# Three quarters of a step's side items ahead of its weighted sums

## The chip, the cores and the metric

The kernel runs on one core of a Trainium2 chip. The metric is the device time of one execution in microseconds; the kernel before has a median of 1729.86 us over three runs (1728.63 to 1734.99).

## The reference

Four layers work in turn on x, of shape (4, 1024, 128), each added to its input after a layer norm: attention with 16 heads of 8 and a distance bias, a feed-forward block, attention with a causal mask, and the same feed-forward block.

```python
x = x + attn_a(_layernorm(x), ...)   # scores/sqrt(8) - slope*|i-j|, softmax, @ v, output projection
x = x + ffn(_layernorm(x), ...)      # h = butterfly(x @ W_exp + b); gelu; butterfly; @ W_con + b
x = x + attn_b(_layernorm(x), ...)   # latent projections, rotary embedding, causal softmax, @ v
x = x + ffn(_layernorm(x), ...)
```

What matters here is one attention head group: `softmax(q @ k.T + bias) @ v`, for 4 batches, 1024 queries and 1024 keys, in float32.

## The kernel before

Attention is cut into units: layer, batch and a group of four heads, 32 units in all (0 to 15 are layer 0, 16 to 31 layer 1). A unit is cut into steps: 512 queries by 128 keys. A unit of layer 0 has 16 steps. A unit of layer 1, under the causal mask, has 12, of which those on the diagonal take fewer columns. There are 448 steps.

In step t TensorE makes the scores of step t+1 (`scores`, L487: two pairs of heads, and L470 where the block has diagonal matmuls for bias or mask), then a part of the side items (`early[t]`), then the weighted sums of step t (`weighted`, L509: exponentials times values, into bank 7 of PSUM), then the rest of the side items (`late[t]`). ScalarE takes the exponentials (`exps`, L647). The scores of a pair need the exponentials of the same pair one step before, since they share banks, and the weighted sums need both pairs' exponentials of their own step.

The softmax needs each row's maximum beforehand, so for a later unit the same scores are made once more in the other orientation. These are the side items of kind `piece` (L542 and diagonal matmuls at L470): 128 queries by up to 512 keys, for one head. VectorE reduces each to a maximum (L775, into MX in layer 0 and MXB in layer 1). A unit has 64 pieces in layer 0 and 48 in layer 1, some four for each step. Heads come in twos, `e` 0 and 1. Two more kinds belong to the same list: `out` (four transposes at L523 of the finished sums, read by VectorE at L788 and L791) and `rows` (one transpose of the maxima at L552, read at L782).

Every side item that uses PSUM has a number k and one of three banks, k mod 3 (`side_bank`, MAX_SLOTS = 3). TensorE waits before item k until the reader of item k-3 is done. Each engine goes through its items in order.

The order is fixed by a planner, `Plan.maxima`: it spreads a unit's pieces over its steps by cost, adds `out` and `rows` at given steps, and cuts each step's list in two, `early` and `late`. Everything else (norms, projections, feed-forward items, stores, loads) is appended to `late` by `begin` and `chunk`, behind what the cut left there.

Of the kernel before, what the change touches and what calls it, by code (L numbers as in the profile page):

```python
# [68 lines left out]
def build(nc, x, out, wqkv, bqk, bv, wout_a, bout, ident, halves, alibi_q, alibi_k, zeros, dist, mask,  # L69
# [3 lines left out]
    with ctx:  # L73
# [178 lines left out]
        class Plan:  # L252
# [68 lines left out]
            def maxima(self):  # L321
                stream, start = [], []
                for u, (layer, _, _) in enumerate(self.units):
                    start.append(len(stream))
                    stream += [(u, i) for i in range(len(self.kinds[layer][1]))]
                n = len(stream)
                start += [n, n + LEAD + 1]

                def pieces(first, end):
                    for p in range(first, end):  # L330
                        if p < n:
                            yield ("piece", *stream[p])
                        for u in range(len(self.units)):
                            if p == start[u + 1] + ROWS_LAG - 1:
                                yield ("rows", u)

                at = start[1] + LEAD
                self.early[-1] = list(pieces(0, at))
                for u, (layer, _, _) in enumerate(self.units):
                    weight = [(CH - lo) + LATENCY for _, _, lo in self.kinds[layer][0]]  # L340
                    end = min(start[u + 2] + LEAD, n + LEAD) if u + 2 < len(start) else n + LEAD
                    cost = [self.kinds[self.units[stream[p][0]][0]][1][stream[p][1]][4] + 64 if p < n else CH
                            for p in range(at, end)]
                    i, spent, done = 0, 0, 0
                    for s, w in enumerate(weight):
                        t = self.first[u] + s
                        done += w
                        begin = i
                        while i < len(cost) and (s + 1 == len(weight)
                                                 or spent + cost[i] / 2 < sum(cost) * done / sum(weight)):  # L350
                            spent += cost[i]
                            i += 1
                        items = list(pieces(at + begin, at + i))
                        if s == self.half(u) + 2:
                            items.append(("out", u, 0))
                        if u and s == 2:
                            items.append(("out", u - 1, 1))
                        cut = (len(items) + 1) // 2
                        self.early[t], self.late[t] = items[:cut], items[cut:]
                    at = end  # L360
                self.late[self.total].append(("out", len(self.units) - 1, 1))
# [547 lines left out]
        def attention_sp(sp):  # L909
# [10 lines left out]
            def side(k, item):  # L920
                if item[0] == "rows":
                    maxima(item[1])
                elif item[0] == "store":
                    stage, b, j = c = item[1]
                    sp.wait_ge(A.low_done, A.low[c, item[2]] + 1)
                    store(sp, stage + 1, b, j, item[2], (A.stored if stage == 0 else A.first_stored)[b])
                elif item[0] == "load":
                    u = item[1]
                    layer, b, _ = A.units[u]
                    if u >= G:  # L930
                        sp.wait_ge(A.exp_done, 2 * A.first[u - G + 1])
                    sp.wait_ge((A.stored if layer else A.first_stored)[b], 64)
                    load_unit(sp, u)
                elif item[0] == "fetch":
                    (fetch_rows, fetch_stages)[item[1]](sp)
                elif item[0] == "rotation":
                    A.wait_used(sp, "value", (-1, B - 1, NC - 1))
                    sp.dma_start(COS[:, :], cos).then_inc(rotation_in, 16)
                    sp.dma_start(SIN[:, :], sin).then_inc(rotation_in, 16)
                elif item[0] == "output":  # L940
                    layer, b, j = c = item[1]
                    A.wait_used(sp, "contract", c)
                    sp.dma_start(out[b:b + 1, j * CH:(j + 1) * CH, :].rearrange("a (t p) d -> p (a t) d", p=P),
                                 X[:, blocks(b, j), :]).then_inc(out_sem, 16)
# [213 lines left out]
```

## Time and profile before

| | |
|---|---|
| median of three runs | 1729.86 us |
| profiled execution | 1736.84 us |
| its span | 1735.0 us |
| TensorE busy | 1563.1 us, 90% |
| VectorE busy | 1220.5 us, 70% |
| ScalarE busy | 950.3 us, 55% |
| GpSimd busy | 247.6 us, 14% |
| granted TensorE clock, mean | 0.937 |

The profiled execution is one that the hardware profiler took beside the timed runs; its own time is 7 us above their median. Busy times are shares of the span. Matmuls overlap on TensorE (two heads' pieces use different rows of the array), so times of its rows don't add up. An engine that is idle costs something only where another waits for what it has not yet begun.

### The profile page before, as it was taken

The numbers are of one execution on the slowest core, as the hardware profiler recorded it, in microseconds if no ns is written. First come the engines' busy times: TensorE is split into PE (matmuls) and PEld (weight loads), VectorE is DVE, ScalarE is ACT, GpSimd is POOL, SyncE is SP. The second block draws the span as 40 slices with busy tenths as digits, with TensorE's granted clock in tenths as the row PEclk, the third lists the DMA queues.
The fourth block names the chain that finished last, engine by engine and source line by source line (L and its number), as shares of the span: only waits on it lengthen the run. The fifth ranks groups of instructions, "written<-read, shape, count | busy, mean of one in ns | idle before, by whom it ended". The sixth has DMA issues, their size and how long they took to land.

```text
span 1735.0 us, 31179 instructions
## 1 busy us (share of the span) xinstructions
PE 1563.1 (90%) x12796; PEld 773.0 (45%) x12796; DVE 1220.5 (70%) x2574; ACT 950.3 (55%) x1146; POOL 247.6 (14%) x282
## 2 busy tenths in 40 slices
PE   1293989999999999999999999999999999999996
PEld 1141444444444444444444444545555555555534
DVE  1292778886788877888868886677756766786731
ACT  1002645665566665566665667455555555556563
POOL 2901674601100001100011000110000000000001
PEclk7556989999999999999999999899999999999998
DMA  8321123211010000100001000011001010000000
GB/s 179 124 85 41 51 77 109 79 57 50 14 63 26 27 24 16 64 22 22 19 31 54 29 28 32 28 63 40 33 27 41 38 39 24 36 31 30 9 2 12
DMA packets 32285, 77.03 MB, mean 44 GB/s; under 512 B 4768, under 2 KB 16304, under 8 KB 27616
## 3 DMA queue, kind: packets, MB, share of 16 engines
q1 hardware_dynamic: 29360, 65.08, 11.0%
q0 software_dynamic: 2784, 9.96, 1.8%
q8 instruction: 101, 1.65, 0.4%
q14 instruction: 40, 0.33, 0.1%
HBM read 55.10 MB, written 20.01 MB: 43 GB/s over the span
## 4 chain that ended last, share of the span: by engine, by line
PE 68%; DVE 14%; SPq 6%; ACT 4%; issue 4%; DMA 2%; POOL 2%; DVEq 0%; ACTq 0%; POOLq 0%
PE PS L509 19%; PE PS L542 17%; PE PS L487 10%; PE PS L470 7%; DVE MX L775 6%; PE PS L523 4%; PE PS L598 4%; PE PS L604 4%; ACT WORK L647 3%; PE PS L614 2%; DVE MXB L775 2%; SPq L963 1%; DMA ks<-SPL 1%; SPq L954 1%; PE PS L517 1%
## 5 line engine op out<-in xcount | busy, mean ns | idle before, releaser
L647 ACT ACTIVATE WORK<-PS 128x1024 f32<-128x1024 f32 (+3 forms) x896 | 787.2, 932 | 617.1 <-PE PS L470 443.0
L775 DVE TENSOR_REDUCE MX<-PS 128x1 f32<-128x512 f32 x1024 | 645.1, 684 | 220.1 <-PE PS L470 133.5
L542 PE MATMUL PS<-KA,QA 50*128 50x512 f32 (+3 forms) x1792 | 586.3, 469 | 91.9 <-DMA QA<-no_max 56.4
L775 DVE TENSOR_REDUCE MXB<-PS 128x1 f32<-128x512 f32 (+3 forms) x768 | 387.7, 552 | 150.1 <-PE PS L470 93.9
L542 PEld LDWEIGHTS PS<-KA,QA 50*128 50x128 f32 x1792 | 262.1, 191 | 495.5 <-issue 255.6
L509 PE MATMUL PS<-WORK,V 128*9 128x512 f32 (+3 forms) x3584 | 437.2, 560 | 0.0
L487 PE MATMUL PS<-QA,KA 50*128 50x512 f32 (+3 forms) x1792 | 340.3, 423 | 43.8 <-DMA QA<-MT 26.2
L487 PEld LDWEIGHTS PS<-QA,KA 50*128 50x128 f32 x1792 | 165.3, 188 | 128.9 <-ACT WORK L647 52.4
L869 POOL TENSOR_TENSOR RS<-VE,HALF 128x4 f32<-128x4 f32 x32 | 32.6, 1020 | 1121.2 <-DVE VE L239 1121.1
L470 PE MATMUL PS<-MASK,HALVES 64*128 64x128 bf16 x2048 | 177.1, 223 | 0.0
L470 PE MATMUL PS<-DIST,HALVES 64*128 64x128 bf16 x2048 | 169.9, 227 | 0.0
L973 POOL TENSOR_TENSOR WORK<-WORK 128x256 f32<-128x256 f32 (+1 forms) x158 | 126.9, 828 | 20.5 <-DMA WORK<-in_up_w 17.8
L470 PEld LDWEIGHTS PS<-DIST,HALVES 64*128 64x128 bf16 x2048 | 81.1, 99 | 91.4 <-issue 72.0
L470 PEld LDWEIGHTS PS<-MASK,HALVES 64*128 64x128 bf16 x2048 | 87.5, 96 | 40.1 <-issue 19.4
L509 PEld LDWEIGHTS PS<-WORK,V 128*9 128x9 f32 x3584 | 53.2, 88 | 78.3 <-issue 49.1
L737 DVE TENSOR_TENSOR X<-PS,X 128x512 f32<-128x512 f32 x32 | 22.1, 690 | 70.7 <-PE PS L604 59.9
L598 PE MATMUL PS<-WORK,WUP 128*128 128x512 f32 x128 | 63.6, 643 | 1.1 <-issue 1.1
L604 PE MATMUL PS<-WDN,WORK 128*128 128x128 f32 x512 | 62.3, 281 | 1.3 <-ACT WORK L685 1.3
L604 PEld LDWEIGHTS PS<-WDN,WORK 128*128 128x128 f32 x512 | 60.0, 196 | 3.8 <-issue 2.3
L685 ACT ACTIVATE WORK<-PS,BUP 128x512 f32<-128x512 f32 x64 | 43.7, 687 | 16.5 <-PE PS L598 16.4
L669 ACT COPY WORK<-PS 128x512 f32<-128x512 f32 x26 | 15.2, 586 | 58.2 <-PE PS L523 58.1
L523 PE MATMUL PS<-ID,OT 128*128 128x128 f32 x256 | 42.8, 291 | 0.2 <-DVE MXB L775 0.2
(88 smaller groups left out, 680.0 us busy)
## 6 DMA issues: line engine op xcount, KB each, us to landing
QA<-qs SPq DMA_DIRECT2D x128, 128.0 KB
KA<-ks SPq DMA_DIRECT2D x64, 256.0 KB
qs<-SPL SPq DMA_DIRECT2D x16, 512.0 KB, 3.6
ks<-SPL SPq DMA_DIRECT2D x16, 512.0 KB, 6.8
WORK<-in_up_w POOLq DMA_DIRECT2D x9, 512.0 KB, 8.5
WORK<-in_down_w POOLq DMA_DIRECT2D x9, 512.0 KB, 4.3
X<-in_x SPq DMA_DIRECT2D x4, 512.0 KB, 16.2
QA<-MT SPq DMA_DIRECT2D x128, 8.0 KB, 1.8
```

The costliest lines, as they stand in the source:

```text
L470: return pe.matmul(to, HALVES[head_rows(e, HALF_ROWS), f, :], block[head_rows(e, HALF_ROWS), f, :], start=False, stop=f == 1)
L487: mm = pe.matmul(score_banks(n)[:, e, lo:CH], KA[rows, g, pair, kb * P:(kb + 1) * P], QA[rows, g, pair, qc * CH + lo:(qc + 1) * CH], start ...
L509: mm = pe.matmul(PS[32 * h:32 * h + VW, OT_BANK, lo:CH], V[:, b, kb, (g * HG + h) * VW:(g * HG + h + 1) * VW], PR[:, t % 2, 2 * pair + e, ...
L523: mm = pe.transpose(bank_[:, t * P:(t + 1) * P], src(t), ID[:, :])
L542: mm = pe.matmul(bank_[:, 0:width], QA[rows, g, pair, qt * P:(qt + 1) * P], KA[rows, g, pair, half * CH:half * CH + width], start=True, st ...
L598: mm = pe.matmul(bank_, WUP[:, n * P:(n + 1) * P], xt, start=True, stop=True)
L604: mm = pe.matmul(bank_[:, t * P:(t + 1) * P], Buffers.gel[j][:, n * CH + t * P:n * CH + (t + 1) * P], WDN[:, n, :], start=(n == 0), stop=( ...
L614: mm = pe.matmul(bank_, WB[:, 2 * item[2] + item[3], :], xt, start=True, stop=True)
L647: nc.scalar.activation(PR[:, t % 2, 2 * pair:2 * pair + 2, lo:CH], score_banks(n)[:, :, lo:CH], ACT.Exp).then_inc(A.exp_done, 1)
L685: s = nc.scalar.activation(Buffers.gel[j][:, n * CH:(n + 1) * CH], bank_, ACT.Gelu, bias=BUP[:, n:n + 1])
L775: nc.vector.tensor_reduce(to, bank_[:, 0:width], AX_X, ALU.max).then_inc(free, 1)
L973: nc.gpsimd.tensor_tensor(dst, a, b, f).then_inc(bfly, 1)
```

## The change

The cut of a step's list moves. With n items, `early` has (3n+3)//4 of them in place of (n+1)//2, rounded down: for 3, 4, 5 and 6 items 3, 3, 4 and 5 in place of 2, 2, 3 and 3.

```diff
@@ -355,7 +355,7 @@
                             items.append(("out", u, 0))
                         if u and s == 2:
                             items.append(("out", u - 1, 1))
-                        cut = (len(items) + 1) // 2
+                        cut = (3 * len(items) + 3) // 4
                         self.early[t], self.late[t] = items[:cut], items[cut:]
                     at = end
                 self.late[self.total].append(("out", len(self.units) - 1, 1))
```

The instructions of VectorE, ScalarE, GpSimd and SyncE stand in the same order as before. On TensorE the weighted sums (L509) stand behind more of the side items. First TensorE in a stretch of layer 1, before: L487 are a step's scores, L542 pieces, L470 the diagonal matmuls, L509 the weighted sums.

```order
 L487 MATMUL PS<-QA,KA 128x512 x4
 L470 MATMUL PS<-MASK,HALVES 128x128 x8
 L542 MATMUL PS<-KA,QA 128x512
 L470 MATMUL PS<-MASK,HALVES 128x128 x2
 L542 MATMUL PS<-KA,QA 128x128
 L470 MATMUL PS<-MASK,HALVES 128x128 x2
 L542 MATMUL PS<-KA,QA 128x128
 L470 MATMUL PS<-MASK,HALVES 128x128 x2
 L509 MATMUL PS<-WORK,V 9x512 x4
 L542 MATMUL PS<-KA,QA 128x256
 L470 MATMUL PS<-MASK,HALVES 128x128 x2
 L542 MATMUL PS<-KA,QA 128x256
```

Three pieces stand ahead of the sums, and three behind. The same place on TensorE with the change:

```order
 L542 MATMUL PS<-KA,QA 128x128
 L470 MATMUL PS<-MASK,HALVES 128x128 x2
 L542 MATMUL PS<-KA,QA 128x256
 L470 MATMUL PS<-MASK,HALVES 128x128 x2
 L542 MATMUL PS<-KA,QA 128x256
 L470 MATMUL PS<-MASK,HALVES 128x128 x2
 L509 MATMUL PS<-WORK,V 9x512 x4
 L542 MATMUL PS<-KA,QA 128x384
 L470 MATMUL PS<-MASK,HALVES 128x128 x2
 L487 MATMUL PS<-QA,KA 128x384 x4
```

The two pieces of 256 columns have gone ahead of the sums, so five stand there and one, of 384 columns, behind. In layer 0 a plain step before reads, on TensorE:

```order
 L509 MATMUL PS<-WORK,V 9x512 x4
 L542 MATMUL PS<-KA,QA 128x512 x2
 L487 MATMUL PS<-QA,KA 128x512 x4
 L470 MATMUL PS<-DIST,HALVES 128x128 x8
 L542 MATMUL PS<-KA,QA 128x512
 L470 MATMUL PS<-DIST,HALVES 128x128 x2
 L542 MATMUL PS<-KA,QA 128x512
 L470 MATMUL PS<-DIST,HALVES 128x128 x2
 L509 MATMUL PS<-WORK,V 9x512 x4
```

and with the change:

```order
 L509 MATMUL PS<-WORK,V 9x512 x4
 L542 MATMUL PS<-KA,QA 128x512
 L487 MATMUL PS<-QA,KA 128x512 x4
 L470 MATMUL PS<-DIST,HALVES 128x128 x8
 L542 MATMUL PS<-KA,QA 128x512
 L470 MATMUL PS<-DIST,HALVES 128x128 x2
 L542 MATMUL PS<-KA,QA 128x512
 L470 MATMUL PS<-DIST,HALVES 128x128 x2
 L542 MATMUL PS<-KA,QA 128x512
 L509 MATMUL PS<-WORK,V 9x512 x4
```

One piece is left between the sums and the next scores, and three stand between the scores and the next sums.

## Rows read from the trace of the kernel before

**Rows 1.** The page, busy times, and the chain by engine.
```profile
PE 1563.1 (90%) x12796; PEld 773.0 (45%) x12796; DVE 1220.5 (70%) x2574; ACT 950.3 (55%) x1146; POOL 247.6 (14%) x282
...
PE 68%; DVE 14%; SPq 6%; ACT 4%; issue 4%; DMA 2%; POOL 2%; DVEq 0%; ACTq 0%; POOLq 0%
```

**Rows 2.** Stretches: us, busy per engine (instructions), clock, DMA share, GB/s.
```profile
636.00:715.50 79.50, 75.46 (x519) 36.86 (x517) 56.95 (x125) 45.16 (x52) 8.11 (x7) 0.96 0.07 28
766.00:813.70 47.70, 47.19 (x394) 20.64 (x393) 41.55 (x73) 32.13 (x35) 0.00 (x0) 1.00 0.06 24
...
1493.94:1526.07 32.13, 31.24 (x331) 16.71 (x329) 25.30 (x56) 19.00 (x27) 0.00 (x0) 1.00 0.10 36
```

**Rows 3.** Waits in 1493.94 to 1526.07: total us, times, longest.
```profile
PEld PS L542 <- DVE MXB L775: 5.3, 10, 0.9
```

**Rows 4.** Timeline, layer 0: start, us, engine, line, operation, count [idle before <-releaser].
```profile
602.46 0.62 PE L509 MATMUL PS<-WORK,V 128*9 128x512 f32 x4
...
603.97 2.48 DVE L775 TENSOR_REDUCE MX<-PS 128x1 f32<-128x512 f32 x4 [0.32 <-PE PS L542]
...
604.24 0.96 PE L542 MATMUL PS<-KA,QA 50*128 50x512 f32 x2
604.71 0.18 PEld L542 LDWEIGHTS PS<-KA,QA 50*128 50x128 f32 x1 [0.52 <-DVE MX L775]
...
605.13 1.04 PE L509 MATMUL PS<-WORK,V 128*9 128x512 f32 x8
...
606.77 2.48 DVE L775 TENSOR_REDUCE MX<-PS 128x1 f32<-128x512 f32 x4 [0.32 <-PE PS L470]
...
607.95 1.05 PE L509 MATMUL PS<-WORK,V 128*9 128x512 f32 x8
```

**Rows 5.** Timeline, layer 0, a step with a third early piece and a turned output.
```profile
541.31 3.08 DVE L775 TENSOR_REDUCE MX<-PS 128x1 f32<-128x512 f32 x5 [0.33 <-PE PS L470]
...
541.84 1.32 PE L542 MATMUL PS<-KA,QA 50*128 50x512 f32 x3
...
542.65 0.18 PEld L542 LDWEIGHTS PS<-KA,QA 50*128 50x128 f32 x1 [0.41 <-DVE MX L775]
...
543.21 1.05 PE L509 MATMUL PS<-WORK,V 128*9 128x512 f32 x8
...
544.74 0.65 PE L523 MATMUL PS<-ID,OT 128*128 128x128 f32 x4
```

**Rows 6.** Timeline, layer 1, unit 26.
```profile
1495.72 0.47 PE L542 MATMUL PS<-KA,QA 50*128 50x512 f32 x1
...
1496.70 0.83 PE L509 MATMUL PS<-WORK,V 128*9 128x384 f32 x8
...
1498.05 0.33 PE L487 MATMUL PS<-QA,KA 50*128 50x128 f32 x1
...
1501.07 0.73 PE L487 MATMUL PS<-QA,KA 50*128 50x512 f32 x4
...
1503.60 0.51 PE L487 MATMUL PS<-QA,KA 50*128 50x512 f32 x2 [0.42 <-ACT WORK L647]
...
1504.33 1.49 DVE L775 TENSOR_REDUCE MXB<-PS 128x1 f32<-128x128 f32 x3 [0.78 <-PE PS L542]
...
1504.52 1.05 PE L509 MATMUL PS<-WORK,V 128*9 128x512 f32 x8
...
1505.82 0.49 PE L487 MATMUL PS<-QA,KA 50*128 50x512 f32 x2
...
1513.25 1.05 PE L509 MATMUL PS<-WORK,V 128*9 128x512 f32 x8
...
1514.86 0.40 PE L487 MATMUL PS<-QA,KA 50*128 50x384 f32 x1
...
1516.50 1.05 PE L509 MATMUL PS<-WORK,V 128*9 128x512 f32 x8
...
1517.91 0.36 PE L487 MATMUL PS<-QA,KA 50*128 50x256 f32 x2
```

## The prediction

> **What bounds the kernel now.** I read the page first, then stretches of one unit each, then the waits of such a stretch, then its timeline. The page puts TensorE busy for 90% and VectorE for 70% of the span, and the chain of waits runs 68% over TensorE and 14% over VectorE [rows 1]. That mix is neither one engine's limit: the two pass a small buffer to and fro. Side items use three PSUM banks in turn, so item k may be written only when the reader of item k-3 is done. In the plain units TensorE's clock is granted in full (1.00) and a unit takes 47.70 us in layer 0 (16 steps, 2.98 each) and 32.13 us in layer 1 (12 steps, 2.68 each) [rows 2]. In that layer 1 unit VectorE is busy 25.30 of 32.13 us, and weight loads of score pieces (L542) wait for the row maxima (L775) ten times, 5.3 us in all [rows 2, 3].
>
> A plain step of layer 0 is, on TensorE: weighted sums W (L509), two late pieces, the next scores S (L487), two early pieces, next W. The timeline gives its loop [rows 4]. W starts at 602.46 and VectorE takes up the first late piece at 603.97, 1.51 us later. Its bank is free for the second early piece at 604.71 (0.74), and the next W starts at 605.13 (0.42): 2.67 us. In the next turn a piece on the diagonal, which has two more small matmuls, lies behind W: 605.13 to 606.77 is 1.64, and 1.18 to the W at 607.95, 2.82 us. If the diagonal piece is the one ahead of W, the last part is 0.56 in place of 0.43 (542.65 to 543.21, [rows 5]). A third early piece ahead of W adds one reduce: 541.31 to 542.65 is 1.34 from the first reduce to the second bank's release, 0.74 and 0.60.
>
> **What the change does to that loop.** It adds no instruction and removes none. VectorE, ScalarE, GpSimd and SyncE keep their order. On TensorE the weighted sums come one item later in 400 of 448 steps and two later in 31, counted from the plan; 17 steps of one item or none stay as they are. W's own condition, the exponentials of its step, is already met by the scores ahead of it, so moving it later frees nobody and delays only what is queued behind it: the late items, the next scores and so ScalarE's next exponentials.
>
> With cut 3 of 4 the last early piece reuses the bank of the one late piece. So the length of the loop is the same at first sight: late piece read, 0.74, last early piece, W. What differs is which pieces are on it and what VectorE has meanwhile.
>
> *Layer 0, one plain unit, per step from W to W.* The pieces come in fours: in half of the steps the first two are on the diagonal, in half the last two. The last two are now the pair on both sides of the loop. (a) Four transitions with the last pair on the diagonal: 1.64+0.74+0.56 = 2.94 in place of 2.82. A lone late piece should be there a little sooner than one of a pair, so I take +0.11 each, +0.44. (b) Two with a plain late and a diagonal early piece: 1.51+0.74+0.56 = 2.81 for 2.67, +0.26. (c) Three with neither: 2.69 for 2.81, -0.36; two more, where S has its own diagonal matmuls and TensorE's work fills the gap, -0.05 each. (d) The two steps with a fifth item (a turned output, "out"): the step ahead of them must now place four pieces before W. The fourth waits for the bank of the first of them, which is issued only after S. Before, the first piece behind diagonal scores goes in at 541.84, 2.17 behind its W (541.31 less 1.64); with one late piece less I put 2.03. It is read 0.5 later and freed 0.74 after that, and 0.56 on, at 3.83, W starts, for 3.55 before (third piece: 1.64+0.74+0.60+0.56): +0.28. With plain scores it is 3.66 for 3.53: +0.13. The step behind saves a lone late piece (0.56 by 543.21 to 544.74 less W's 0.97) and gets a third early one (0.24): -0.31 twice [rows 5]. (e) The step with the transposed maxima: four early items, +0.25. The sum is about +0.25 us for a unit, 16 units: +4 us. Its bounds: without the gains in (c) and half of those in (d), +1.0 a unit, +16 us; without (b) and (e), -0.25, -4 us.
>
> *Layer 1, one plain unit.* Here the steps have three to six pieces of unequal width, and ahead of W stand five of six twice, four of five twice, all three in three steps, and three of four in the rest. The times are those of the unit that begins at 1493.94 [rows 6].
> Step 1: before, three pieces, W at 1496.70, three pieces, S at 1498.05. After, five pieces run in a row with three banks. The fourth waits for the first, which comes behind the scores (issued 1495.72, read 0.64 later, freed 0.74 after that): 1497.10, and the fifth until about 1497.3. With 0.42 for the last, W starts at 1497.7, +1.0. Behind W there is only one piece, so S comes 0.76 (a W of 384 columns) and 0.38 later, 1498.84: +0.8. The next step has a waiting piece less and gives 0.4 back: S at 1501.07 becomes 1501.44, +0.4.
> The scores at 1503.60 wait for ScalarE, which moves with the scores before: +0.4 stays.
> Step 4: four pieces in a row after these scores, VectorE empty. The fourth waits for the first's reduce, which starts 0.73 behind the scores (1503.60 to 1504.33) and takes 0.2 and the release 0.13. W at 1504.52 becomes 1505.45, +0.9, and S at 1505.82 becomes 1506.80, +1.0. An out step gives back 0.4: +0.6.
> Step 7: the second run of five. By the same waits W at 1513.25 becomes 1515.07 (+1.8). Before, S had three pieces ahead of it (1.61 to 1514.86), now one (0.97+0.38): 1516.42, +1.5.
> Step 8: two pieces, the transposed maxima and one more before W, the last waiting for the first's reduce: W at 1516.50 becomes 1518.56, and the scores at 1517.91 come at 1519.9, +2.0.
> Steps 9 to 11: the last early piece waits for the one late piece, +0.2 in all. I take +2.2 us a unit.
> Units 16 to 29 have this pattern, 14 of them: +31 us. The last two have few pieces and are put at nothing. Four of the 14 carry the blocks of the feed-forward and projections behind W. There a shorter late run may save a few tenths, so I don't raise the figure for them. Bounds: only what has not been given back by the middle of the unit (+0.6) and the wait of step 7 once (+0.6) is 1.2 a unit, +17; if none of the 0.4s comes back it is 3.2, +45.
>
> **Sum.** The profiled execution is 1736.84 us, a span of 1735.0 and 1.84 around it. 1736.84+4+31 = 1772. The median of the three runs is 1729.86, 7 us under the profiled one. The difference, not the level, is what I work out, so 1729.86+35 = 1765. The ends are 1730-4+17 = 1743 and 1730+16+45 = 1791.
>
> **Rivals.**
> *No change.* The gives-back are larger than I think: waits for ScalarE (1503.60) and the heavy steps take up the delays, and the single late piece spares what the run of five costs. For it: 0.4 of 0.8 in step 1 is back one step later, and the steps with feed-forward work have TensorE work enough to hide a reduce. Against: a wait for ScalarE only takes up a delay of W behind the scores that ScalarE waits for, and here these scores are themselves late. With layer 1 at nothing only layer 0's +4 is left: 1734.
> *Faster.* VectorE gets a third piece before W and so has work all through W's 0.97 us; at present it is empty 0.32 or 0.33 us in each plain step of layer 0 [rows 4]. If it is then never empty at the scores, (c) and the gains of (d) hold and (a), (b), (e) and all of layer 1 cost nothing: 1.1 us in each of 16 units, 18 us, 1712. It decides whether the reduce of the single piece behind W lasts until the first piece behind the scores is there. By the rows it doesn't: that reduce runs from 1.51 to 2.11 us behind W, and the first piece behind the scores goes in at 1.78 (602.46 to 604.24) and is there 0.5 later, 2.3, or 2.6 where the scores or the piece have diagonal matmuls. VectorE is then empty twice a step, 0.2 to 0.5 us the second time. In layer 1 the claim has to hold against runs of five with three banks.
> *The clock falls.* In both plain units of rows 2 it is 1.00, but 0.96 in a unit with more waits (636.00 to 715.50). If the longer waits brought the whole kernel to 0.96, TensorE's busy 1563.1 us would take 1563.1 x 0.04 = 63 us more on top of the waits: about 1820. Against: even units with waits up to 0.9 us a step have 1.00, and 0.96 goes with feed-forward work there. The Trainium skill (TensorE: Matmul & The Clock Gate, A second HAM failure mode: psum-queue depth-cycling) says that a kernel that cycles through PSUM banks can idle TensorE briefly between groups often enough for the clock to go down and up again. This kernel cycles through banks in just that way. By that rule each stretch with added waits would also pay in clock; by the rows, ten such waits in 32.13 us leave the clock full.
>
> **Chances.** The forecast 0.76, no change 0.13, faster 0.07, the clock 0.04. The forecast's own range is 1743 to 1791; the range given goes down to 1735 to take in part of the no-change case. About 0.5%, 8.6 us, is what a measurement here can tell from no change. Faster by more than that has 0.08 (the faster case and a tail of no change), within it 0.13, slower 0.79.
>
> **What would show it.** The plain unit of layer 0 near 48.0 us and that of layer 1 near 34.3. In a plain step of layer 0, two idle times of VectorE (behind the last reduce, and behind the late piece's) in place of one. In the runs of five, two waits of L542 for L775 in a row, W a microsecond or more later, and one piece behind it. Waits of L542 for MXB well above ten and 5.3 us in the layer 1 unit. Clock still 1.00. I am wrong if the layer 1 unit stays within 0.5 us of 32.13, or if layer 0 moves by more than 1 us a unit either way, or if the loss sits in the feed-forward units alone.

## The result: slower by 3.7%

The kernel with the change takes 1798.34 us (median of 4 runs, 1795.2 to 1800.38), the one before 1730.74. The ratio is 1.0372, with a 95% interval from 1.0347 to 1.0396: 60 to 69 us slower. The sign was forecast. The size was not: 1765 was said, up to 1791, and the loss is about 67 us where 35 were worked out.

The page of the kernel after, the three lines that answer to [rows 1]:

```profile
span 1794.6 us, 31179 instructions
...
PE 1592.0 (89%) x12796; PEld 805.8 (45%) x12796; DVE 1223.7 (68%) x2574; ACT 951.6 (53%) x1146; POOL 247.6 (14%) x282
...
PE 68%; DVE 14%; SPq 6%; issue 4%; ACT 4%; DMA 2%; POOL 2%; DVEq 0%; ACTq 0%; POOLq 0%
```

The same instructions are busy for nearly the same time on VectorE (1223.7 for 1220.5 us) and ScalarE, and the shares of the chain have not moved. TensorE is busy 29 us longer with the same instructions (1592.0 for 1563.1). The page does not say why, nor where the rest of the loss lies, so one has to go to stretches. Here are the plain units 10 and 29 of the kernel after and, in the middle, unit 9, which turns a chunk of rotated keys between its steps. Columns are as in [rows 2].

```profile
783.89:831.89 48.00, 47.39 (x396) 22.31 (x394) 41.55 (x73) 32.18 (x35) 0.00 (x0) 1.00 0.06 24
...
731.29:783.89 52.60, 50.92 (x408) 23.74 (x406) 44.60 (x79) 32.68 (x36) 3.78 (x3) 1.00 0.11 41
...
1669.42:1703.96 34.54, 32.05 (x331) 17.16 (x329) 25.68 (x57) 19.00 (x27) 0.00 (x0) 1.00 0.01 2
```

A plain unit of layer 0 went from 47.65 (the distance between its first weighted sums) to 48.00, one of layer 1 from 32.13 to 34.54. Unit 9 went from 50.54 to 52.60. All of these stretches are at full clock. The stretch of unit 9 in the kernel before is:

```profile
715.51:766.05 50.54, 50.02 (x407) 22.43 (x405) 44.54 (x78) 32.81 (x36) 3.78 (x3) 1.00 0.11 42
```

The places where weighted sums begin, read from both timelines for all 448 steps, split the 59.6 us between the two spans so: units 0 to 3 12.4, units 4 to 15 12.6 (of which units 6, 7, 10 and 11, which have little beside pieces, together 1.7), units 16 to 29 35.0, units 30 and 31 1.0, and the lead-in -1.4. Some of this is TensorE's clock, which was lower in the one profiled execution than in the other; the last section puts a price on it. The other 8 us between 59.6 and 67.6 come from the profiled executions: that of before lies 6 above its median, that of after (1796.46) 2 below.

Waits in unit 29 of the kernel after, to be read against [rows 3] (start of line: who waits, then for whom):

```profile
ACT WORK L647 <- PE PS L470: 12.2, 9, 2.6
PEld PS L542 <- DVE MXB L775: 6.0, 12, 0.9
...
PEld PS L487 <- ACT WORK L647: 3.0, 5, 0.9
...
PEld PS L523 <- DVE MXB L775: 1.3, 2, 0.9
```

The waits of pieces for VectorE rise from 5.3 to 6.0 us only, 12 in place of 10, so that row alone does not hold the loss of 2.4 us. More of it stands in what comes behind the long runs: the scores wait 3.0 us for ScalarE, where they waited 1.5 before, and the turned outputs (L523) 1.3 us for VectorE, where the kernel before has no such wait in its unit. The row of the kernel before for the scores is:

```profile
PEld PS L487 <- ACT WORK L647: 1.5, 2, 0.7
```

These idle times overlap and do not add up to a loss. The distance from one step's sums to the next does. The run of five in that unit:

```profile
1687.51 0.73 PE L487 MATMUL PS<-QA,KA 50*128 50x512 f32 x4
...
1688.29 0.47 PE L542 MATMUL PS<-KA,QA 50*128 50x128 f32 x2
...
1688.93 0.89 DVE L775 TENSOR_REDUCE MXB<-PS 128x1 f32<-128x512 f32 x2 [0.73 <-PE PS L470]
1689.67 0.38 PEld L542 LDWEIGHTS PS<-KA,QA 50*128 50x128 f32 x2 [0.71 <-DVE MXB L775]
...
1690.31 0.12 PEld L509 LDWEIGHTS PS<-WORK,V 128*9 128x9 f32 x8
```

The first piece of the run goes in behind the scores at 1688.29. VectorE, which has been empty for 0.73 us, takes it up at 1688.93. Only at 1689.67 may the fourth piece be written, and the fifth 0.2 us later. The weighted sums stand behind them at 1690.31. From the first piece to the release of its bank it is 1.38 us: 0.64 on the way to VectorE and 0.74 for its reduce over 512 columns and the release. From one step's sums (1685.94) to these it is 4.37 us, for 3.67 before.

### The profile page after: what moved, and what is told of

Same layout as the page of the kernel before. It is cut to its first block, busy times and chain, and to the rows that moved or that the text cites. A ratio compares the mean times of both kernels' runs of the same rounds, so it can differ in the third digit from the quotient of the medians.

```text
span 1794.6 us, 31179 instructions
## 1 busy us (share of the span) xinstructions
PE 1592.0 (89%) x12796; PEld 805.8 (45%) x12796; DVE 1223.7 (68%) x2574; ACT 951.6 (53%) x1146; POOL 247.6 (14%) x282
## 4 chain that ended last, share of the span: by engine, by line
PE 68%; DVE 14%; SPq 6%; issue 4%; ACT 4%; DMA 2%; POOL 2%; DVEq 0%; ACTq 0%; POOLq 0%
PE PS L509 19%; PE PS L542 17%; PE PS L487 9%; PE PS L470 7%; DVE MX L775 5%; PE PS L523 4%; PE PS L598 3%; PE PS L604 3%; DVE MXB L775 3%; ACT WORK L647 3%; PE PS L614 2%; PE PS L517 2%; SPq L963 1%; DMA ks<-SPL 1%; SPq L954 1%
## 5 line engine op out<-in xcount | busy, mean ns | idle before, releaser
L542 PE MATMUL PS<-KA,QA 50*128 50x512 f32 (+3 forms) x1792 | 630.3, 461 | 119.9 <-DMA QA<-no_max 54.1
L542 PEld LDWEIGHTS PS<-KA,QA 50*128 50x128 f32 x1792 | 297.6, 193 | 478.9 <-DVE MX L775 218.5
L509 PE MATMUL PS<-WORK,V 128*9 128x512 f32 (+3 forms) x3584 | 439.9, 563 | 0.0
L487 PE MATMUL PS<-QA,KA 50*128 50x512 f32 (+3 forms) x1792 | 389.6, 431 | 44.8 <-DMA QA<-MT 27.8
L487 PEld LDWEIGHTS PS<-QA,KA 50*128 50x128 f32 x1792 | 190.8, 189 | 147.5 <-ACT WORK L647 66.1
L470 PE MATMUL PS<-DIST,HALVES 64*128 64x128 bf16 x2048 | 198.7, 228 | 0.0
L470 PE MATMUL PS<-MASK,HALVES 64*128 64x128 bf16 x2048 | 191.0, 224 | 0.0
L470 PEld LDWEIGHTS PS<-DIST,HALVES 64*128 64x128 bf16 x2048 | 96.8, 99 | 89.7 <-issue 72.2
L470 PEld LDWEIGHTS PS<-MASK,HALVES 64*128 64x128 bf16 x2048 | 95.9, 97 | 43.8 <-issue 21.6
L509 PEld LDWEIGHTS PS<-WORK,V 128*9 128x9 f32 x3584 | 53.3, 88 | 64.2 <-issue 24.6
L788 DVE RECIPROCAL RD<-PS 128x16 f32<-128x16 f32 x64 | 16.5, 257 | 56.7 <-PE PS L523 56.6
L523 PEld LDWEIGHTS PS<-ID,OT 128*128 128x128 f32 x256 | 28.0, 145 | 49.2 <-issue 32.8
```

What stands on the lines that cost most here:

```text
L470: return pe.matmul(to, HALVES[head_rows(e, HALF_ROWS), f, :], block[head_rows(e, HALF_ROWS), f, :], start=False, stop=f == 1)
L487: mm = pe.matmul(score_banks(n)[:, e, lo:CH], KA[rows, g, pair, kb * P:(kb + 1) * P], QA[rows, g, pair, qc * CH + lo:(qc + 1) * CH], start ...
L509: mm = pe.matmul(PS[32 * h:32 * h + VW, OT_BANK, lo:CH], V[:, b, kb, (g * HG + h) * VW:(g * HG + h + 1) * VW], PR[:, t % 2, 2 * pair + e, ...
L523: mm = pe.transpose(bank_[:, t * P:(t + 1) * P], src(t), ID[:, :])
L542: mm = pe.matmul(bank_[:, 0:width], QA[rows, g, pair, qt * P:(qt + 1) * P], KA[rows, g, pair, half * CH:half * CH + width], start=True, st ...
```

## Experiments

The theories are these. A: a run of more than three items ahead of the sums costs a round trip, since its fourth waits for the bank of its own first; C: the lone late piece costs, wherever it stands; D: beside A there is a loss where the third piece's bank is read by another engine; B and E: what the traces show in the first units is the clock's; I: heavy steps hide the waits. Each ratio below is to the kernel before, run on the same chip. TensorE's clock was not the same in all runs. Where that matters, the loss "at equal clock" is given as well, an estimate whose working stands in the last section.

### One layer at a time

```diff
-cut = (len(items) + 1) // 2
+cut = (3 * len(items) + 3) // 4 if layer == 0 else (len(items) + 1) // 2    # l0_only
+cut = (3 * len(items) + 3) // 4 if layer == 1 else (len(items) + 1) // 2    # l1_only
```

> The new cut in the units of layer 0 alone, the old one in layer 1. In the two traces the units 0 to 15 together lost 25 us and units 16 to 29 lost 35. Theory A (each layer's loss is made by its own runs of pieces ahead of the weighted sums and nothing crosses over): 25 us above the kernel before, about 1756. Rival B (layer 0's loss is mostly the disturbed start, where the clock was low for longer in that one profile): under 12 us, below 1743.

> The new cut in layer 1 alone. Theory A: 35 us above the kernel before, about 1766; the plain unit of layer 1 at 34.5 us as with the whole change, layer 0 as before. With rival B it would have to carry over 50 us, above 1780.

Layer 0 alone: 1762.01, ratio 1.0161 (1.0127 to 1.0195), 28 us where A said 25. Layer 1 alone: 1769.0, ratio 1.0204 (1.0175 to 1.0234), 35 us as A said. Together 63 of 67. So the sum is made by layers, and layer 0's large share is real in timed runs, where the prediction had 4 us. At equal clock the two are 24 and 30 us, of 54 for the whole change.

### Runs of four and five, and the rest

```diff
+cut = min(3, (3 * len(items) + 3) // 4)                                     # cap3
+cut = (3 * len(items) + 3) // 4 if len(items) > 4 else (len(items) + 1) // 2  # long_only
```

> The new cut, but never more than three items ahead of the weighted sums: the steps of five and six items go back to three, those of three and four keep three. Theory A (what costs is a run of four or five on three banks, whose last pieces wait for the reduces of the run's own first ones): nearly all of the 67 us is gone, 1720 to 1742. Rival C (what costs is the lone late piece: two heads' pieces no longer overlap behind the sums, and VectorE is empty twice a step): that is kept in 17 to 20 of 28 steps, so at least half of the loss stays, 1765 or more.

> The counterpart: the new cut only in steps of five and six items (105 of 448 steps), the old one in all others. Theory A: nearly the whole loss, 1780 to 1805. Rival C: under half of it, below 1765.

At most three ahead: 1750.07, ratio 1.0108 (1.0068 to 1.0148), 19 us. That is 8 us above what A allowed and 15 below what C wanted. Only the steps of five and six items: 1798.35, ratio 1.0367 (1.0325 to 1.0409), as slow as the whole change. Part of that is the clock, which was 0.925 to 0.932 in these runs and 0.933 to 0.936 with the whole change. At equal clock the long steps cost 47 us and three ahead everywhere 10, and the whole change 54. A stands against C, but is not all. The plain units say the same (windows of at most three, then of the long steps alone, units 10 and 29 each):

```profile
785.12:832.60 47.48, 47.22 (x395) 22.34 (x394) 41.65 (x73) 32.19 (x35) 0.00 (x0) 1.00 0.06 25
1633.36:1666.12 32.76, 31.55 (x332) 17.11 (x330) 25.28 (x57) 19.01 (x27) 0.00 (x0) 1.00 0.01 3
```

```profile
785.16:833.06 47.90, 47.30 (x394) 20.62 (x393) 41.41 (x73) 32.09 (x35) 0.00 (x0) 1.00 0.06 24
1677.02:1710.92 33.90, 31.87 (x331) 16.95 (x329) 25.69 (x56) 19.02 (x27) 0.00 (x0) 1.00 0.01 2
```

Of layer 1's 2.4 us in a unit, the runs of four and five alone make 1.8. Three ahead in every step makes 0.6. In layer 0's unit 10, weight loads are busy 22.34 us with at most three ahead, as with the whole change (22.31) and above the 20.64 before, and yet the unit is no slower (47.48). So the lone late piece with its longer weight loads, which is what C blames, costs nothing there.

Two single steps separate two mechanisms cleanly. In unit 9, from the sums of step 1 to those of step 2, it is 5.00 us before and 5.00 with at most three ahead, but 6.72 with the change and 6.72 with the long steps alone. This is the place in the kernel after:

```profile
738.37 0.69 DVE L822 SCALAR_TENSOR_TENSOR WDNT<-PS,SIN 128x512 f32<-128x512 f32 x1 [0.17 <-PE PS L614]
...
739.16 0.69 DVE L827 TENSOR_TENSOR WORK<-WORK,WDNT 128x512 f32<-128x512 f32 x1
...
739.89 0.43 DVE L834 CAST SPL<-WORK 128x512 fp32r<-128x512 f32 x1
740.23 2.48 DVE L775 TENSOR_REDUCE MX<-PS 128x1 f32<-128x512 f32 x4
...
740.97 0.18 PEld L542 LDWEIGHTS PS<-KA,QA 50*128 50x128 f32 x1 [1.26 <-DVE MX L775]
```

The banks of the two turned items are free once L822 has read them. VectorE still has the sum and the cast of the rotation to do (L827, L834) before it reaches the run's first piece at 740.23. Three pieces fit into the free banks. The fourth waits 1.26 us for a reduce that queues behind work of another kind. The kernel with at most three ahead has the same rotation there and loses nothing.

In unit 2, from the sums of step 4 to those of step 5, it is 3.50 us before and 3.49 with the long steps alone, but 4.31 with the change and 4.32 with at most three ahead. The kernel after there:

```profile
311.46 0.69 ACT L678 ACTIVATE SIN<-PS,BQK 128x512 f32<-128x512 f32 x1 [1.68 <-PE PS L609]
...
312.04 0.68 ACT L678 ACTIVATE SPL<-PS,BQK 128x512 fp32r<-128x512 f32 x1
...
312.78 0.18 PEld L542 LDWEIGHTS PS<-KA,QA 50*128 50x128 f32 x1 [0.51 <-ACT SPL L678]
```

Behind the sums stand one piece and a query block (L609). The third early piece of the next step takes the query's bank, and that is read by ScalarE, twice. Before, the second and last early piece took the bank of a late piece.

### The price of the round trip, with short reduces

Both kernels with each piece's reduce over 128 of its columns (`bank_[:, near:near + P]`, the diagonal block where there is one); the rest of the maximum is left out.

> The kernel before, with each piece's reduce over 128 of its columns alone, those of the diagonal block where there is one (the rest of the maximum is left out). VectorE's reduce should fall from 684 to about 284 ns. It is the base of the next run. Theory A: the loop over the reduce shortens by 0.4 us a plain step, so it is itself faster than the kernel before, by 60 to 170 us.

> The same short reduces with the new cut. Theory A (what the change costs is waits for reduces of the run's own first pieces): with reduces of 0.28 us they nearly go, so this is at most 25 us above the run with short reduces and the old cut. Rival C (what costs is TensorE's own lone pieces, whose weight load stands open behind the sums, and lost overlap of the two heads): that doesn't depend on the reduce, and 45 us or more of the 67 stay.

With the old cut 1632.92, ratio 0.9411 (0.9362 to 0.9461), 100 us faster and within what was expected; with the new 1691.26, ratio 0.9754 (0.9695 to 0.9814). The new cut still costs 58 us (53 at equal clock), where A in its first form allowed 25. That form is wrong: the run's wait is not mainly for the reduce. Windows of the two, units 10 and 29, old cut first:

```profile
718.14:761.06 42.92, 42.92 (x396) 19.45 (x394) 17.43 (x72) 31.98 (x35) 0.00 (x0) 1.00 0.07 27
1509.17:1539.76 30.59, 29.70 (x331) 16.33 (x330) 13.44 (x56) 19.02 (x27) 0.00 (x0) 1.00 0.01 3
```

```profile
745.00:788.97 43.97, 43.84 (x395) 20.61 (x394) 17.57 (x74) 31.98 (x35) 0.00 (x0) 1.00 0.07 26
1570.65:1602.76 32.11, 30.52 (x331) 16.80 (x330) 13.39 (x58) 19.00 (x27) 0.00 (x0) 1.00 0.01 3
```

VectorE is now busy for 13.4 of 32 us, so it is no bound by any count, and the plain unit of layer 1 still loses 1.5 of its 2.4 us. Here is a run of five with short reduces, the same step as the one shown with the result:

```profile
1588.54 0.47 PE L542 MATMUL PS<-KA,QA 50*128 50x128 f32 x2
...
1589.18 0.49 DVE L776 TENSOR_REDUCE MXB<-PS 128x1 f32<-128x128 f32 x2 [0.73 <-PE PS L470]
...
1589.52 0.38 PEld L542 LDWEIGHTS PS<-KA,QA 50*128 50x128 f32 x2 [0.31 <-DVE MXB L776]
...
1590.16 0.12 PEld L509 LDWEIGHTS PS<-WORK,V 128*9 128x9 f32 x8
```

The reader's part has fallen from 0.74 to 0.34 us, and the way to it is 0.64 us as before. So 0.98 us of the 1.38 remain, and the fourth piece still waits for its bank. C predicted 45 us or more here and was right in the number, but its mechanism had fallen in the pair before. What the two pairs leave is A with another price: a round trip between the engines, most of which stays when the reader's own work is short. No run had another number of banks than three, so that the loss would go with a fourth bank is not shown.

### The first four units

```diff
+cut = min(3, (3 * len(items) + 3) // 4) if u >= 4 else (len(items) + 1) // 2   # cap3_from4
+cut = (3 * len(items) + 3) // 4 if u < 4 else (len(items) + 1) // 2            # after_u03
+cut = (3 * len(items) + 3) // 4 if 4 <= u < 14 and u not in (6, 7, 10, 11) else (len(items) + 1) // 2   # after_ffn
```

> At most three items ahead of the sums, and that from unit 4 on; units 0 to 3 keep the old cut. By the trace of the run with at most three everywhere, units 4 to 29 lose 3 us and units 0 to 3 lost 19. Theory D (the first four units have a loss of their own, since there the third piece's bank is the one of a query block that ScalarE reads behind its exponentials): 1728 to 1740, within 0.5% of the kernel before. Rival E (the medians differ for another reason, spread over the kernel, and the first units are only noise of the clock in one profile): still 1745 to 1752.

> The new cut in units 0 to 3 alone. In the profile of the whole change they lose 12 us, in that of the new cut in layer 0 alone 15, but TensorE's clock was low there for longer, which may be those two executions' own. Theory D (a loss of the order itself, from third pieces that wait for ScalarE's reading of a query block and from runs of four behind VectorE's own work): 8 to 16 us above the kernel before. Rival E (the clock of one profile): under 5 us.

> The new cut in units 4, 5, 8, 9, 12 and 13 alone, those of layer 0 whose late lists hold the feed-forward, projection and rotation items of a chunk. Theory D: they lose about 1.7 to 2.4 us each by their run's fixed waits (unit 9 50.5 to 52.6), so 8 to 12 us in all. Rival I (heavy steps hide a reduce, as the prediction had it): within 3 us of the kernel before.

At most three, from unit 4 on: 1740.92, which is 1 us above what D allowed, ratio 1.0013 (0.9982 to 1.0045), so -3 to 8 us. At most three everywhere had cost 19, but that does not put 19 us into units 0 to 3. In the trace of that run these units took 18.8 us more than before, and TensorE was at its lower clock for 64 us between 160 us and their end, for 30 in the kernel before. At equal clock at most three costs 10 us everywhere and 6 from unit 4 on, which leaves about 4 for the first four units. D's mechanism is there, as unit 2 shows, but most of the size that D gave it was the clock's. E's number, 1745 or more, did not come either.

The new cut in units 0 to 3 alone: 1737.42, ratio 1.0028 (0.9993 to 1.0064), -1 to 11 us. That interval holds both the low end of D and E. At equal clock it is 6 us. The trace of this run is not used, since its clock was lower (0.926) than in any of its other runs.

The new cut in the six feed-forward units alone: 1744.22, ratio 1.0053 (1.0024 to 1.0083), 9 us (13 at equal clock), and its trace gives 11.6 us more in units 4 to 13. That is as D said, and the cover of rival I is not there.

### The other way, and better versions

```diff
+cut = (len(items) + 3) // 4                                               # quarter
+cut = len(items) // 2 if layer == 0 else (len(items) + 1) // 2            # floor_l0
+cut = len(items) // 2                                                     # floor_both
```

> The mirror of the change: a quarter ahead, (n+3)//4, so four items become one and three, five two and three, six two and four. Theory A': a run behind the sums is fed while VectorE works, so the only new waits are in the steps of six, where the fourth late piece waits for the first: within 15 us of the kernel before, 1715 to 1748, on either side. Rival H (any uneven cut costs as much as the change did): 1780 or more.

A quarter ahead: 1794.35, ratio 1.0355 (1.0316 to 1.0393). The expectation missed by far, and rival H holds as a number. About 20 of the 61 us go with the clock (0.924 to 0.929), and 42 are left at equal clock. The plain units did behave as expected (unit 10 48.12 us, unit 29 32.24), but units 4, 8 and 12 lost 3.4, 5.0 and 6.1 us, and units 0 to 3 22, clock included. There three late pieces now stand in one run with the late items of a chunk. That suggests that a run is to be counted from the sums to the scores with everything in it, not pieces alone; no run tested it.

> The old cut rounded down in layer 0 alone: its steps of five items have two ahead of the sums and three behind, in place of three and two. Theory A' (each item of a run ahead of the sums beyond what the banks freed earlier hold costs a round trip or a reduce, while behind the sums VectorE has their 0.97 us to work in): the turn into such a step falls from 3.5 to 2.8, the turn out of it rises from 3.15 to 3.3 or 3.4, so the plain unit of layer 0 goes from 47.7 to about 46.3 and the kernel is 10 to 22 us faster. Rival F (the old halves are already a balance, and what is taken from one run is paid in the other): within 5 us.

> The same rounding down in both layers; in layer 1 it changes the steps of three items (one ahead, two behind) and of five (two and three). Theory A': layer 1 too gets faster, by 0.3 to 1 us a unit, 4 to 14 us more than the run in layer 0 alone. Rival F: layer 1 stays at 32.13 us for a plain unit, or rises, as the waits for ScalarE's exponentials set it.

Rounded down in layer 0: 1725.48, ratio 0.9964 (0.9935 to 0.9993), 6 us faster. The plain unit goes to 46.52, as expected, but the whole gained less than the 10 to 22 us that were said. In both layers: 1735.03, ratio 1.0019 (0.9994 to 1.0043), no gain. Its plain unit of layer 1 takes 32.9 in place of 32.1 us, so rival F is right for layer 1.

The diagonal pieces out of the loop, in layer 0 (`made` are the four pieces of a block of queries, old order: half 0 for both heads, half 1 for both; the lines that fill `made` and add it to `pieces` are left out here):

```diff
+            if not causal and len(made) == 4:
+                first, last = [x for x in made if x[5] is not None]
+                inner = [x for x in made if x[5] is None]
+                made = [first, inner[1], inner[0], last]
```

> The kernel before, old cut, in layer 0 with each group of four pieces in the order diagonal, plain, plain, diagonal, the two heads still in turn. The loop of a plain step is sums, first late piece, its reduce, last early piece, sums: it holds pieces 3 and 2 of the group and never 1 and 4. Theory A: every plain step with 2.81 becomes 2.67, ten or so of 16 in a unit, so the plain unit of layer 0 goes from 47.7 to about 46.3 and the kernel is 15 to 22 us faster, 1710 to 1717. Rival C (TensorE's work in a step sets the time, and that is the same): no change, 1725 or more.

> Both edits for layer 0 at once: diagonal pieces first and last of four, and five items cut into two and three. They touch different waits, so Theory A' adds them: plain unit of layer 0 near 45 us, 20 to 35 us faster than the kernel before, 1698 to 1713. Rival G (once the loop is shorter VectorE or TensorE's own work is the bound): no better than the better of the two alone.

The order alone: 1726.17, ratio 0.9953 (0.9925 to 0.9981), 8 us, half of the 15 to 22 that were expected, though its plain unit came to 46.28 as expected. Both edits: 1717.31, ratio 0.9908 (0.988 to 0.9936), 16 us faster than the kernel before, for 20 to 35 expected; of all that were run this is the fastest that does the whole work. Unit 10 of the order alone, of the rounding alone and of both, each from its own trace:

```profile
758.75:805.03 46.28, 45.88 (x396) 21.90 (x393) 41.84 (x73) 32.00 (x35) 0.00 (x0) 1.00 0.07 25
```

```profile
758.25:804.77 46.52, 46.31 (x395) 20.53 (x394) 41.43 (x73) 32.10 (x35) 0.00 (x0) 1.00 0.06 25
```

```profile
757.99:802.96 44.97, 44.97 (x397) 21.58 (x394) 41.76 (x73) 32.02 (x35) 0.00 (x0) 1.00 0.07 26
```

The two add up in a plain unit: 47.65, less 1.4, less 1.1, is 45.15, and 44.97 was measured. Over the kernel each brings less than the plain unit times 16 (22 and 18 us), since units at the start and with feed-forward items don't gain alike: by the trace of the order alone, units 4, 5, 8, 9, 12 and 13 gained 4.4 us together and units 6, 7, 10 and 11 5.2.

## The prediction against what the runs showed

*The loop and its parts: right in the main.* Transitions of unit 10 came out as 2.94 or 2.95 four times (a) and as 2.69 and 2.68 (c), as said. Of (b) one took 2.81 as said and the other 2.92, and a third of (c) took 2.78 and kept nearly its old length. The first step ahead of a turned output took 3.81 for 3.83 said, the second 3.54 for 3.66, and those behind lost 0.27 each where 0.31 was said. The step with the maxima lost 0.14 where 0.25 was said. These misses cancel, and the plain unit came to 48.00, for 48.0. One loop in the kernel after:

```profile
804.46 1.05 PE L509 MATMUL PS<-WORK,V 128*9 128x512 f32 x8
...
806.41 0.93 PE L542 MATMUL PS<-KA,QA 50*128 50x512 f32 x2
806.84 0.18 PEld L542 LDWEIGHTS PS<-KA,QA 50*128 50x128 f32 x1 [0.47 <-DVE MX L775]
...
807.40 1.05 PE L509 MATMUL PS<-WORK,V 128*9 128x512 f32 x8
```

Sums to sums 2.94, the last early piece waiting 0.47 us at 806.84, and 0.56 from there to the sums.

*VectorE empty twice a step: wrong for most steps.* In this step its reduces start at 806.10, after 0.46 us of nothing, and follow each other from there:

```profile
806.10 2.49 DVE L775 TENSOR_REDUCE MX<-PS 128x1 f32<-128x512 f32 x4 [0.46 <-PE PS L470]
```

Two of the first transitions of the unit do have two idle times:

```profile
785.52 0.69 DVE L775 TENSOR_REDUCE MX<-PS 128x1 f32<-128x512 f32 x1 [0.19 <-PE PS L470]
786.38 1.89 DVE L775 TENSOR_REDUCE MX<-PS 128x1 f32<-128x512 f32 x3 [0.17 <-PE PS L542]
```

In the other plain steps there is one. With one late piece the scores come sooner, the first early piece is there before that reduce ends, and there is one gap. That was named as the point which decides for rival "faster". In most steps it fell on that rival's side, and the kernel was slower all the same, because the loop, and not VectorE's work, sets the step. The argument against the rival was the wrong one.

*Layer 1: right.* +2.2 us a unit were said and the plain units 25 and 29 showed 2.4. The weighted sums of steps 1, 4, 7 and 8 of unit 29 stood 0.80, 0.70, 1.60 and 1.94 us later than before, where the working had 1.0, 0.9, 1.8 and 2.06. Steps 9 to 11 added 0.47 for 0.2 said. So these sums were put 0.1 to 0.2 us too late, and the end of the unit was taken too cheap. Units 16 to 29 took 35.0 us more in the two traces, for 31. TensorE was at the lower clock for 34 us in them, for 20 before, so at equal clock it is about 30.

*Layer 0's units that are not plain: the step that failed.* The sum took +0.25 us "for a unit, 16 units: +4 us", and for the heavy units of layer 1 it argued that they might save a little. By the traces units 4, 5, 8, 9, 12 and 13 lost 10.4 us and units 0 to 3 12.4, where 2.5 stood in the sum. The timed runs give 9 us for the six feed-forward units and 28 us for layer 0; at equal clock it is 13, 6 for units 0 to 3, and 24 for the layer. The term was mis-sized by about 20 us, since its working looked only at which bank a piece takes within plain steps. In a mixed list the third piece's bank is one that ScalarE reads late, and the run's first piece may be queued on VectorE behind 1.1 us of rotation. Heavy steps don't hide a reduce, they lengthen the round trip. The upper bound (1791) was taken from plain units too, so it held neither.

*The clock: the second term that was off.* The prediction put it at nothing. The plain units have 1.00 as said, but TensorE was at the lower clock for about 26 us more in the timed runs of the change than in those of the kernel before, which goes with some 10 us. With that term the sum of the steps comes out: 24 for layer 0, 30 for layer 1 and 10 for the clock are 64 of 67. Without it the loss would have been 54 us, about 1785, inside the range, but with layer 0 still 20 us off. The prediction also set its rival of the clock wrongly: it let the whole kernel fall to 0.96, while the mean over the span was 0.937 already.

*The price of a wait: right.* The prediction had 0.64 us from a run's first piece to its reader and 0.74 to the release of its bank, and the run of five in unit 29 shows these two (1688.29, 1688.93, 1689.67). What was wrong is the expectation for the short reduces, which left the 0.64 out and took the wait to be the reduce's alone.

*No change, faster:* fell. The kernel is 60 to 69 us slower, and neither waits for ScalarE nor feed-forward steps took up the delays.

## What to carry to other kernels

With n buffers in a ring and an in-order producer, look at each run of items between two long operations: from item n+1 on, each waits for a full round trip of its own run (1.38 us here, with three buffers, the only number that was run), and what stands behind the run (here the sums and the next scores) waits with it. Ask for each item whose reader frees its buffer and what that reader has queued ahead. If the loop over the ring sets the step, shorten what lies on the loop, by putting the longer items where it doesn't pass, before moving work about.

## What the hardware showed beyond that

TensorE's clock is granted at half (1.2 of 2.4 GHz) for single short stretches in steady work, in other units from one execution to the next. In the kernel after, step 4 of unit 26 took 3.78 us where the same step of unit 25 took 2.50. Columns as in [rows 2], each time the step before and then this one, unit 26 first:

```profile
1549.83:1552.74 2.91, 2.31 (x22) 1.15 (x20) 2.14 (x5) 2.91 (x5) 0.00 (x0) 1.00 0.13 53
1552.74:1556.52 3.78, 3.78 (x22) 1.77 (x20) 1.66 (x5) 1.42 (x2) 0.00 (x0) 0.55 0.12 52
...
1515.30:1518.21 2.91, 2.32 (x22) 1.16 (x21) 2.14 (x5) 2.91 (x5) 0.00 (x0) 1.00 0.16 62
1518.21:1520.71 2.50, 2.50 (x22) 1.19 (x20) 1.89 (x5) 1.45 (x2) 0.00 (x0) 1.00 0.12 52
```

In the step before, TensorE was busy 2.31 of 2.91 us in the one unit and 2.32 of 2.91 in the other, with the same instructions, and the clock fell in one alone. What made it fall is open.

Two plain units of layer 1 show the price in the run with a quarter ahead. Unit 22 had the clock at 0.73 and unit 29 at 1.00:

```profile
1393.95:1434.32 40.37, 39.80 (x331) 20.27 (x330) 25.98 (x56) 18.75 (x27) 0.00 (x0) 0.73 0.07 27
1676.53:1708.77 32.24, 31.17 (x330) 16.36 (x330) 25.51 (x56) 19.00 (x27) 0.00 (x0) 1.00 0.01 3
```

A mean of 0.73 over 40.37 us is 22 us at the lower level (twice the missing 0.27), and the unit took 8.1 us longer: 0.37 us lost for each us at the lower level. The step of unit 26 gives 0.38 (1.28 us lost, 3.4 at the lower level).

The timed executions say the same. The kernel before was timed 76 times beside the experiments, from 1722 to 1749 us, with a mean clock of 0.929 to 0.946. A mean clock is turned into time at the lower level by 2 x (1 - clock) x span. The times then lie on a straight line, 1654 us and 0.38 for each us at the lower level, and scatter about it by 1.4 us (standard deviation). So nearly all of what one execution of this kernel differs from the next is the clock. With this price each run can be set against the kernel before at equal clock. This is an estimate; us, means over the timed executions:

| | clock | of the loss, by the clock | loss at equal clock |
|---|---|---|---|
| the change | 0.934 | 10 | 54 |
| layer 0 alone | 0.937 | 4 | 24 |
| layer 1 alone | 0.937 | 5 | 30 |
| at most three ahead | 0.933 | 9 | 10 |
| steps of five and six alone | 0.929 | 18 | 47 |
| at most three, from unit 4 on | 0.941 | -2 | 6 |
| units 0 to 3 alone | 0.941 | -2 | 6 |
| six feed-forward units alone | 0.942 | -3 | 13 |
| a quarter ahead | 0.927 | 20 | 42 |

The parts now add up: both layers give 54, and at most three with the long steps 57. The two columns need not add up to the measured loss, since the kernel before had its own clock beside each run. By the clock's records in the traces, from 160 us to the last unit, it was at the lower level for 65 us in the kernel before, 80 in that after and 124 with a quarter ahead. Whether the cut itself lowers the clock is shown only in part. The four executions of the change lie within the 76 of the kernel before. The eight with the long steps alone and with a quarter ahead lie between 0.924 and 0.932, and six of them at or below 0.929, the lowest of the kernel before. No run isolated the reason.
